# Eight token tiles turned by the matrix engine, seven load buffers, and attention weights in long runs

### Which function is being tuned?

```python
# T = 4096, D = 2048, H = 16 query heads, G = 4 key/value heads, DQ = DV = 128
def attn(h):                                   # h = layernorm(x)
    q, k, v = rope(h @ Wq), rope(h @ Wk), h @ Wv
    scores = (q @ k.T + alibi) / sqrt(128)
    scores = 30.0 * tanh(scores / 30.0)
    probs = softmax(where(causal, scores, -inf))
    return (probs @ v) @ Wo + bo
def ffn(h):
    gate, up = split(h @ ternary_quant(w_gate_up).T)     # 2 * 8192 columns
    return rms_norm(silu(gate) * up) @ ternary_quant(w_proj).T
x = x + attn(layernorm(x))
x = x + ffn(layernorm(x))
```

### Which lines change?

- Tiles 0 to 7 are turned by `transpose` on the matrix engine: 16 blocks of 128x128 a tile, half into bank `pf4t`, half into `pf5t`, copied to `lnfm` by VectorE and ScalarE. Tiles 8 and up still use the DMA transpose. `q_in` for tiles 0 and 4 is a DMA copy out of `lnfm`.
- Tiles 2 to 6 are loaded into buffers of their own (`xp2` to `xp6`, in room not yet used), beside `xt0` and `xt1`.
- Wk, Wv and Wq are laid out on the host so that each load reads long runs: 32 KB a partition for Wk and Wv, 8 KB a partition for a head of Wq; they were runs of 2 KB and 512 B.
- The loads are ordered: wv waits for wk, tiles 2 and 3 for wk, tiles 4 to 8 for wv; the first three heads of Wq come after the K pieces of unit 1. Constants and tables move to ScalarE's queue, most of them behind unit 1.
- In the prologue the statistics of the next unit, the small GpSimd steps and the scaling stand behind the K pieces of the current unit instead of ahead of them.

```diff
     w2 = np.asarray(ins["w_proj"], dtype=np.float32).reshape(128, DC, 4, 128, 4, 4)
     w2t = w2.transpose(1, 2, 3, 4, 0, 5).reshape(DC * 4 * 128, 2048)
     wt = np.concatenate([w1t, w2t], axis=0)
+    wq = np.ascontiguousarray(np.asarray(ins["Wq"], dtype=np.float32).reshape(DC, 128, H, 128).transpose(2, 1, 0, 3)
+                              ).reshape(H * 128, D)
+    wk, wv = (np.ascontiguousarray(np.asarray(ins[n], dtype=np.float32).reshape(DC, 128, GW).transpose(1, 0, 2)
+                                   ).reshape(128, DC * GW) for n in ("Wk", "Wv"))
     p = np.arange(128, dtype=np.int64)
     in_maps = []
     for c in range(8):
...
         o = at(o, f"cosk{i}", [128, 256], F32)
         o = at(o, f"sink{i}", [128, 256], F32)
 
+    for i, off in ((2, 42), (3, 50), (4, 58), (5, 66), (6, 101.5)):
+        at(off * KB, f"xp{i}", [128, D], F32)
+
     o = at(121.5 * KB, "ctxb0", [128, 8 * 512], BF16)
     for i in range(4):
         o = at(o, f"wob{i}", [128, H * 128], BF16)
...
     return P.pq[:, o: o + 4 * width(m, j)]
 
 
+def x_tile(t):
+
+
+    if 2 <= t <= 6:
+        return f"xp{t}", 16
+    if t % 2:
+        return "xt1", 16 * (1 if t == 1 else 2 if t == 7 else t // 2 - 1)
+    return "xt0", 16 * (1 if t == 0 else t // 2 - 2)
+
+
+def turned_half(P, u, i, half):
+
+    return P.b[f"lnfm{u % 2}"][:].rearrange("p (dc n) -> p dc n", n=256)[:, 8 * half:8 * half + 8, i * 128:(i + 1) * 128]
+
+
+def turned_bank(P, half):
+    return (P.p5 if half else P.p4)[:].bitcast(BF16)
+
+
 def pe_program(e, P):
     s, b = P.s, P.b
 
...
         bank_free(p)
         if kind == "K":
             if c == 0:
-                e.wait_ge(s["tr0"], 16 * (a + 1))
-                e.wait_ge(s["tr1"], 16 * (a + 1))
+                if a < 4:
+                    e.wait_ge(s["tout4"], 2 * a + 2)
+                    e.wait_ge(s["tout5"], 2 * a + 2)
+                else:
+                    e.wait_ge(s["tr0"], 16 * (a - 3))
+                    e.wait_ge(s["tr1"], 16 * (a - 3))
                 if a == 0:
-                    e.wait_ge(s["const"], 112)
                     e.wait_ge(s["wk"], 16)
             ln = b[f"lnfm{a % 2}"]
             for dc in range(DC):
...
             return
         r = ROPED[p]
         e.wait_ge(s["raw"], r + 1)
+        if r == 0:
+            e.wait_ge(s["rotc"], 16)
         e.matmul(part(P, bank_of(p), 256, 512), b["rot_pt_sb"][:], b[f"raw_{r % 2}"][:], start=True, stop=True
                  ).then_inc(s["rot"], 1)
 
...
                           start=False, stop=(j == 2 * m + 1 and i == 3))
         mm.then_inc(s["dnmm"], 1)
 
+    def turn(t):
+
+        e.wait_ge(s["lnout"], t + 1)
+        if t == 0:
+            e.wait_ge(s["idc"], 16)
+        for half in range(2):
+            if t:
+                e.wait_ge(s["tout5" if half else "tout4"], t)
+            for i in range(8):
+                m = e.transpose(turned_bank(P, half)[:, i * 128:(i + 1) * 128],
+                                b[f"ln{t % 2}"][:, (8 * half + i) * 128:(8 * half + i + 1) * 128], b["ident_sb"][:])
+            m.then_inc(s["turned4"], 1)
+
+    turn(0)
+    turn(1)
     before = None
-    for p in PRO:
+    for i, p in enumerate(PRO):
         project(p)
         if before:
             rotate(before)
         before = p
+        if i % 6 == 5 and i < 18:
+            turn(i // 3 + 1)
+            turn(i // 3 + 2)
     rotate(before)
+    e.wait_ge(s["const"], 96)
     scores(0)
     scores(1)
     for k in range(NS):
...
 
 
 def act_program(e, P):
-    s, b = P.s, P.b
+    s, b, ap = P.s, P.b, P.ap
 
     def scale(t):
 
         u, i = divmod(t, 2)
         e.wait_ge(s["lnsm"], 4 * u + 4)
         if t >= 2:
-            e.wait_ge(s[f"tr{i}"], 16 * u)
-            if t % 4 == 2:
-                e.wait_ge(s["qin"], 16 * (t // 4 + 1))
+            if t < 10:
+                e.wait_ge(s["turned4"], 2 * t - 2)
+            else:
+                e.wait_ge(s[f"tr{i}"], 16 * (u - 4))
+                if t % 4 == 2:
+                    e.wait_ge(s["qin"], 16 * (t // 4 + 1))
         ls = b[f"lns{u % 2}"]
-        e.activation(out=b[f"ln{i}"][:], in_=b[f"xt{i}"][:], func=AF.Identity, scale=ls[:, i:i + 1], bias=ls[:, 2 + i:3 + i]
+        e.activation(out=b[f"ln{i}"][:], in_=b[x_tile(t)[0]][:], func=AF.Identity, scale=ls[:, i:i + 1], bias=ls[:, 2 + i:3 + i]
                      ).then_inc(s["lnout"], 1)
 
     def evacuate(p):
...
                 e.wait_ge(s["t1"], r - 1)
             e.activation(out=b[f"raw_{r % 2}"][:], in_=part(P, bank, 0, 256), func=AF.Copy).then_inc(s["raw"], 1)
 
+    def turned_out(t):
+        e.wait_ge(s["turned4"], 2 * t + 2)
+        if t >= 4:
+            e.wait_ge(s["kmm"], G * (t // 2 - 1))
+            e.wait_ge(s["vmm"], 2 * (t // 2 - 1))
+            e.wait_ge(s["qin"], 16)
+        e.activation(out=turned_half(P, t // 2, t % 2, 1), in_=turned_bank(P, 1).rearrange("p (dc n) -> p dc n", n=128),
+                     func=AF.Copy).then_inc(s["tout5"], 1)
+
+    e.dma_start(out=b["ident_sb"][:], in_=ap["ident"]).then_inc(s["idc"], 16)
+    e.dma_start(out=b["rot_pt_sb"][:], in_=ap["rot_pt"]).then_inc(s["rotc"], 16)
     for u in range(2):
-        scale(2 * u)
-        scale(2 * u + 1)
+        for n_, t_ in (("cosk", "cos_fm"), ("sink", "sin_fm")):
+            e.dma_start(out=b[f"{n_}{u}"][:], in_=ap[t_][:, u * 256:(u + 1) * 256]).then_inc(s[f"ktab{u}"], 16)
+    scale(0)
+    turned_out(0)
+    scale(1)
+    turned_out(1)
     for u in range(4):
         for p in kv_pieces(u):
+            if p == ("V", 2 * u, 0):
+                scale(2 * u + 2)
+                scale(2 * u + 3)
             evacuate(p)
         if u < 3:
-            scale(2 * u + 4)
-            scale(2 * u + 5)
+            turned_out(2 * u + 2)
+            turned_out(2 * u + 3)
+        if u == 1:
+            for src, dst in [("ones_sq", "ones_sq_sb"), ("blk4", "blk4_sb"), ("bo_fm", "bo_fm_sb"),
+                             ("abias", "abias_sb"), ("mask", "mask_sb"), ("dq", "dq_sb")]:
+                e.dma_start(out=b[dst][:], in_=ap[src]).then_inc(s["const"], 16)
+            for n_, t_ in (("cosq", "cos_fm"), ("sinq", "sin_fm")):
+                e.dma_start(out=b[f"{n_}0"][:].rearrange("p (c n) -> p c n", c=2),
+                            in_=ap[t_].rearrange("p (c n) -> p c n", n=512)[:, 0:2, 0:128]).then_inc(s["qtab0"], 16)
     for p in PRO[24:]:
         evacuate(p)
-    e.wait_ge(s["const"], 112)
+    e.wait_ge(s["const"], 96)
     for k in range(NS):
         m, h, j = STEPS[k]
         n = 4 * width(m, j)
...
     def statistics(t):
 
         u, i = divmod(t, 2)
-        e.wait_ge(s[f"xt{i}"], 16 * (u + 1))
+        e.wait_ge(s[x_tile(t)[0]], x_tile(t)[1])
         if u >= 2:
             e.wait_ge(s["lnsm"], 4 * (u - 1))
         for q in range(4):
-            e.bn_stats(out=b[f"bst{i}"][:, q * 6:q * 6 + 6], in_=b[f"xt{i}"][:, q * 512:(q + 1) * 512]
+            e.bn_stats(out=b[f"bst{i}"][:, q * 6:q * 6 + 6], in_=b[x_tile(t)[0]][:, q * 512:(q + 1) * 512]
                        ).then_inc(s["bnst"], 1)
         e.wait_ge(s["bnst"], 4 * t + 4)
         e.bn_aggr(out=b[f"mv{u % 2}"][:, 2 * i:2 * i + 2], in_=b[f"bst{i}"][:]).then_inc(s["mv"], 1)
...
         else:
             if h == 0:
                 e.wait_ge(s["qmm"], 3 * H)
-                e.wait_ge(s["tr0"], 16 * NU)
-                e.wait_ge(s["tr1"], 16 * NU)
+                e.wait_ge(s["tr0"], 16 * (NU - 4))
+                e.wait_ge(s["tr1"], 16 * (NU - 4))
                 e.wait_ge(s["qin"], 16 * 8)
             cx = ctx_b(P, h)[:, 256:512]
         e.wait_ge(s["rec"], hh + 1)
         e.tensor_tensor(cx, acc[:, 0:256], b[f"rec{hh % 2}"][:], ALU.mult).then_inc(s["ctx"], 1)
 
+    def turned_out(t):
+        e.wait_ge(s["turned4"], 2 * t + 1)
+        if t >= 4:
+            e.wait_ge(s["kmm"], G * (t // 2 - 1))
+            e.wait_ge(s["vmm"], 2 * (t // 2 - 1))
+            e.wait_ge(s["qin"], 16)
+        e.tensor_copy(turned_half(P, t // 2, t % 2, 0), turned_bank(P, 0).rearrange("p (dc n) -> p dc n", n=128)
+                      ).then_inc(s["tout4"], 1)
+
     statistics(0)
     statistics(1)
+    turned_out(0)
+    turned_out(1)
     for u in range(4):
-        statistics(2 * u + 2)
-        statistics(2 * u + 3)
         for p in kv_pieces(u):
             if p[0] == "K":
                 turned(p)
+        statistics(2 * u + 2)
+        statistics(2 * u + 3)
+        if u < 3:
+            turned_out(2 * u + 2)
+            turned_out(2 * u + 3)
     for p in PRO[24:]:
         turned(p)
-    e.wait_ge(s["const"], 112)
+    e.wait_ge(s["const"], 96)
     bias(0)
     bias(1)
     causal(0)
...
 
 def pool_program(e, P):
     s, b, ap = P.s, P.b, P.ap
-    w3 = "(dc p) n -> p dc n"
 
     def load_wq(n):
         h = n % H
         if n >= 3:
             e.wait_ge(s["qmm"], n - 2)
-        e.dma_start(out=b[f"wqh{n % 3}"][:].rearrange("p (dc n) -> p dc n", n=128),
```

(80 more changed lines are left out.)

### What does the profiler show before the change?

The page is one execution under the profiler, slowest core; times in us unless marked ns, Lnnn a source line. Parts: engine busy times, 40 slices in busy tenths (PEclk is TensorE's granted clock), DMA queues, the critical chain, the costliest instruction groups (busy, mean ns, idle before and its releaser), DMA issues.

```text
span 2680.8 us, 41495 instructions; the slowest of 8 cores (2657.6 to 2680.8 us)
## 1 busy us (share of the span) xinstructions
PE 2341.0 (87%) x13760; PEld 1347.2 (50%) x13760; DVE 2001.4 (75%) x2122; ACT 1700.1 (63%) x1484; POOL 396.1 (15%) x611
## 2 busy tenths in 40 slices
PE   0776778877886887878899999999999999999999
PEld 0555556666674565633344444444444444444444
DVE  1345557666665566647898998989898899999996
ACT  0243556777887788874566666666666666555553
POOL 1343323322231111000000000000000000000000
PEclk9998989988999999999899999999999999999999
DMA  9797997885446654066344444444444445555552
GB/s 194 164 142 109 139 128 105 127 120 91 56 49 107 133 76 64 25 150 130 56 71 71 71 72 72 76 72 73 71 72 71 71 75 107 111 113 107 118 110 56
DMA packets 289472, 256.26 MB, mean 96 GB/s; under 512 B 222704, under 2 KB 241520, under 8 KB 285168
## 3 DMA queue, kind: packets, MB, share of 16 engines
q0 software_dynamic: 167904, 153.11, 40.6%
q1 hardware_dynamic: 121360, 100.49, 15.4%
HBM read 365.76 MB, written 19.92 MB: 144 GB/s over the span
## 4 chain that ended last, share of the span: by engine, by line
PE 67%; ACT 9%; DVE 7%; issue 7%; DMA 4%; SPq 3%; POOL 1%; DVEq 0%; ACTq 0%; POOLq 0%
PE pq L631 32%; PE pq L661 16%; ACT u L721 4%; ACT p L726 3%; DMA lnfm<-ln 2%; SPq L1191 2%; DVE u L846 2%; DVE bst L812 2%; PE pq L518 2%; PE pf6t L476 1%; PE pf4t L538 1%; PE pf5t L538 1%; DVE rec L868 1%; PE pf7t L476 1%; PE pf7t L493 1%
## 5 line engine op out<-in xcount | busy, mean ns | idle before, releaser
L631 PE MATMUL pq<-ln2x,aw 128*128 128x512 bf16 x4096 | 920.1, 380 | 11.5 <-DVE ln2x L990 9.8
L631 PEld LDWEIGHTS pq<-ln2x,aw 128*128 128x128 bf16 x4096 | 401.3, 98 | 471.8 <-issue 20.0
L740 ACT ACTIVATE aw<-raw 128x2048 bf16<-128x2048 bf16 x192 | 402.6, 2097 | 280.6 <-PE pq L661 179.6
L846 DVE SCALAR_TENSOR_TENSOR u<-dq_sb,pq 128x1024 f32<-128x1024 f32 x320 | 355.1, 1111 | 263.1 <-PE pq L518 184.8
L661 PE MATMUL pq<-hn,aw 128*128 128x512 bf16 x2048 | 452.5, 379 | 0.0
L922 DVE TENSOR_REDUCE wsum<-raw 128x128 f32<-128x2048 bf16 x192 | 437.6, 2279 | 0.0
L744 ACT ACTIVATE sg<-raw 128x2048 bf16<-128x2048 bf16 x192 | 398.1, 2073 | 3.8 <-DVE aw L951 3.7
L721 ACT ACTIVATE u<-u,abias_sb 128x1024 f32<-128x1024 f32 x320 | 337.3, 1054 | 71.2 <-DVE u L846 70.6
L726 ACT ACTIVATE p<-u 128x1024 bf16<-128x1024 f32 x320 | 310.8, 971 | 47.9 <-ACT u L721 1.3
L661 PEld LDWEIGHTS pq<-hn,aw 128*128 128x128 bf16 x2048 | 200.6, 98 | 227.9
L1148 POOL DMA_DIRECT2D raw<-wt x192 | 101.5, 529 | 1368.9 <-ACT sg L744 871.9
(11 more groups left out here) (117 smaller groups left out, 2478.8 us busy)
## 6 DMA issues: line engine op xcount, KB each, us to landing
raw<-wt POOLq DMA_DIRECT2D x192, 512.0 KB, 5.1
xt<-x_all SPq DMA_DIRECT2D x32, 1024.0 KB, 6.7
wqh<-wq POOLq DMA_DIRECT2D x64, 512.0 KB, 7.0
wob<-wo POOLq DMA_DIRECT2D x28, 512.0 KB, 9.3
x1s<-x1h SPq DMA_DIRECT2D x32, 256.0 KB, 4.8
x1l<-x1s SPq DMA_DIRECT2D x16, 512.0 KB, 5.1
out_fm<-obuf SPq DMA_DIRECT2D x32, 256.0 KB, 3.4
x1h<-x_ofm SPq DMA_DIRECT2D x4, 1024.0 KB, 28.0
```

Source lines behind the costliest of these rows:

```text
L631: m = e.matmul(pf(P, g % 4), chunk(P, blk, c), ln2x(P, c, tc), start=(c == 0), stop=(c == DC - 1))
L740: e.activation(out=b[f"aw{k % 4}"][:].rearrange("p (q r j) -> p q r j", q=4, r=4), in_=w4, func=AF.Abs, scale=2.0).then_inc(s["wabs"], 1)
L846: e.scalar_tensor_tensor(b[f"u{k % 2}"][:, 0:4 * w].rearrange("p (i n) -> p i n", i=4), b["dq_sb"][:].rearrange("p (i n) -> p i n", i=4)[: ...
```

### How fast was the old version?

| | before |
|---|---|
| median of 3 runs | 2680.82 us (2673.45 to 3000.34) |
| profiled execution, its own time | 2682.34 us |
| its span (slowest core, core 7) | 2680.8 us |
| spans of the eight cores | 2657.6 to 2680.8 us |
| PE busy | 2341.0 us (87%) |
| DVE busy | 2001.4 us (75%) |
| ACT busy | 1700.1 us (63%) |
| POOL busy | 396.1 us (15%) |
| DMA packets | 289472, 256.26 MB; under 512 B 222704 |
| PE busy between 0 and 50 us | 0.00 us |
| PE busy between 50 and 100 us | 24.80 us |
| PE busy between 100 and 150 us | 38.50 us |

### Faster or slower?

Run time went up by 1.4%.

The changed kernel takes 2718.95 us (median; 2710.84 to 2726.6), before 2679.66 us. The ratio is 1.0144, 95% interval 1.0124 to 1.0165: about 39 us slower. Each ratio in this document is taken against executions of the kernel before in the same session, with the executions in the slow state of one die left out, so it is not the quotient of the medians printed beside it. The profiled execution took 2710.84 us, so its trace shows less than the whole loss.

The account below looks back on a forecast made before the run. It took the prologue to wait on DMA loads and transposes, and early attention to run with DMA 0.96 busy. Sum: 2681 - 26 - 22, about 2633 us; range from about 2690 us to over 54 us saved.

Parts of the forecast that it names:

- adverse case: Whole kernel: each of four units stretches by 10 us more and early attention gives nothing, about 2690 us.
- the path of the prologue: Before attention: the matrix engine waits for data DMA brings and turns; first K at 69.2 us, first scores at 158.4.
- The first K projection comes at 32 us: Prologue: first K at about 32 us in place of 69.2, with wk there by 25 to 30 us.
- From the first K to the first scores it takes 100 us: Prologue: 100 us in place of 89, so first scores at about 132 us, 26 us saved.
- The first 400 us of attention gain 22 us: Early attention: token loads and remaining transposes come sooner as DMA time is freed, 22 us saved.
- latency of softmax: Early attention: much of the matrix engine's idle time, busy 66 of 92 us, is softmax latency, limiting the gain to 22 us.
- A Wq load in long runs frees DMA time, which attention turns into time: Early attention: Wq loads land in about 5.1 us in place of 9.8, freeing roughly a quarter of DMA time.
- a gain of over 54 us: Whole kernel: over 54 us saved if early attention is truly bound by DMA; held more likely than a loss.

### Why was the prediction wrong?

It forecast 2633 us, 48 us saved; measured were 39 us lost, past its adverse case of 2690 us. It named the path of the prologue rightly and mis-sized what stands on it, and it took the wrong sign for the long runs. The main cause of the loss is where the change put the statistics and small steps of the next unit, behind the K pieces of the current one: with these put back ahead, and nothing else, the kernel took 2674.2 us.

1. *The first K projection comes at 32 us.* It came at 42 us (before: 70). With the weights in their old layout it came at 30.6 us: beside the Wk load in 32 KB runs, the second token tile was ready for its statistics at 24.91 us, beside 2 KB runs at 14.56 us. The step asked only when Wk would be there (25 to 30 us; it landed 24.2 us after its issue at 1.6 us, so that part held) and took the second tile, loaded beside it, as long there.

2. *From the first K to the first scores it takes 100 us.* This is the step that failed and that cost most; the first step was 10 us short, and the second half of the fourth was wrong. It took 119.5 us (161.3 less 41.8, median core; 89.3 before), so all of the 28 us won at the start were used up. The term was mis-sized though its mechanism had been named: statistics, small steps, scaling and turning of a unit run in series behind its K pieces. In the changed kernel's timeline units start 30.6 us apart (132.74 less 102.13): two tiles of statistics end at 121.7 us, the scaled tile is there at 126.3 us, and TensorE had been idle for 7.17 us. Counted nowhere was what the gap does to the clock: the granted clock was 0.82 between 42 and 124 us, and 0.50, the lower of its two levels (1.2 and 2.4 GHz), between 96 and 102 and between 126 and 132 us, right behind the gaps; the first K piece after each gap took 3.57 us in place of 1.91. With the statistics and small steps put back ahead of the K pieces, and nothing else, units start 20.5 us apart (103.16 less 82.62), the clock is 1.00 on the profiled core (0.94 at least), first scores come at 123.6 us and the kernel takes 2674.2 us, ratio to before 0.9943. **This placement is the main cause of the measured loss: undoing it is worth 2.0%, 54 us by the ratios and 45 us by the medians, more than the whole 1.44%, 39 us, lost.** The turning itself is the smaller term: at full clock eight blocks take 0.61 us, so the 128 blocks take about 10 us, and with the waits for the copies out of the banks a unit's turn takes 4.5 us (98.64 to 103.16).

3. *The first 400 us of attention gain 22 us.* They lost: from the first scores to attention step 32 it took 201.3 us in place of 176.9. The same placement also makes tiles 8 and 9 late, the first that a DMA transpose turns: their statistics start at 147.1 us, the transposes are issued around the time of the first scores, and the first K fill waits until 177.6 us in place of 162.1. With only these two tiles' statistics and small steps moved ahead, the fill came at 162.8 us and the kernel took 2700.3 us, 0.93% less by the ratios. With the statistics of all units ahead the fill came at 139.8 us, yet again 16.2 us behind the first scores, so placement does not explain all of that wait. The step also held that much of TensorE's idle time there is latency of softmax. In the kernel before, between 158 and 250 us, the lists of waits give 1.8 us for a softmax step, 6.1 for the DMA transposes, 5.7 for rotated Q and 5.5 for other rotations.

4. *A Wq load in long runs frees DMA time, which attention turns into time.* The first half is right, but for its size: the DMA share of 158 to 250 us fell from 0.96 to 0.68 and a load's landing from 9.8 to 7.5 us, not to 5.1. The second half is wrong: the busy share of the DMA engines was not what limited. Single DMA transposes were, for which the fill waits. With Wq in 8 KB runs their latest landing rose from about 16 to over 23 us at the median core, and TensorE's idle time in front of them between steps 8 and 32 was 28.3 us in place of 16.0. The layout alone, on the kernel before, cost 0.45% (2694.5 us); taking it out of the changed kernel gave back 0.7% (2702.4 us); Wq alone in 512 B or 2 KB runs, with the statistics ahead, took 2662.7 and 2653.2 us where 8 KB runs took 2674.2. The load of the stored contexts in the output projection was slowed too: TensorE waits for it on all eight cores with 8 KB runs (6.9 to 19.9 us changed), before on one (12.3 us). There 2 KB runs do not help as 512 B runs do: with 2 KB the wait stands on all eight cores (4.7 to 16.9 us), with 512 B on three (14.3 to 17.5 us). How a long run delays another queue inside a DMA engine is not visible here; the packets of the Pool queue, by its bytes landed, were 0.25 KB on average with 512 B runs (11.01 MB in 43344 packets) and 3.6 KB with 8 KB runs (10.00 MB in 2745). The Trainium skill, "DMA: Bandwidth & Descriptors", section "Queues, rings and completion order", says that an engine takes turns between queues and drains a whole packet before it switches. Later landings beside longer packets agree with that in direction; no run here shows the turns themselves, and with 2 KB runs, packets of 1.0 KB, the transposes landed no later than with 512 B.

5. *The way to lose.* The prediction's adverse case had ten more microseconds in each of four units and no gain in attention, about 2690 us (its own terms add up to 2695), and it held a gain of over 54 us for more likely than this case. By the median cores of the profiled executions the start was 10 us later than forecast, the series cost 20 us beyond its estimate, half of the adverse case's 40, and attention up to the last scores lost 32 us in place of gaining 22. The part in attention came from two effects that the prediction did not have: the late tiles 8 and 9, and the long runs.

With both placement and Wq's run length undone, the rest of the change (turning on the matrix engine, the buffers, the order of the loads, long runs of Wk and Wv) is worth about 1.0 to 1.2% (ratios 0.9898 and 0.9876); how this divides was not tried. Nor was the old layout of Wk, with its first K at 30.6 us, together with statistics ahead. In both versions the first K fill stands 10 us behind the first scores (3 before); whether earlier loads of tiles 8 and 9 would close this was not tried.

### What carries over to other kernels?

When a stage moves from one engine to another, write down for each engine what now stands between the end of its last piece and the start of the next unit; here a series over three engines behind the last K piece left gaps of 7 us, and the slow clock behind each gap cost time again: units started 30.6 us apart in place of 20.5. A freed DMA share is worth nothing by itself: look at the single transfer that is waited for, and at its latest landing rather than its median. Beside such a transfer, try runs of middling length for the other loads: here 2 KB did as well as 512 B in time, and 8 KB did not.

### What did the hardware show that was not expected?

- Loads in long runs slowed their neighbours in other queues though they kept the DMA engines less busy: Wq in 8 KB runs took the Pool queue from 52.4% to 28.4% and the latest landing of a DMA transpose from about 16 us to between 23 and 26 us (median of the cores); with 2 KB runs it was 16.6 us.
- The same with a plain load: a 1 MB token tile beside Wk in 32 KB runs was ready for its statistics at 24.91 us, beside 2 KB runs at 14.56 us.
- With idle gaps of 7 us every 30 us the granted clock was 0.82 between 42 and 124 us; without them it was 1.00, although the matrix engine did more work (71.22 us busy in place of 58.71).
